# A four-layer transformer chain on one core: how the first feed-forward quantises the last layer's weights, and where the second attention's weights are prepared

### What is the reference?

```python
# 2: first feed-forward; w = lut[idx], 1376 inner columns
h = silu(x @ gate.T) * (x @ up.T)
y = h @ down.T
# 3: second attention; the four query heads of a group are summed against one key,
# scores = sum_g (x W_Q[g]) k, so that the kernel can add the four W_Q first
scores = einsum('bqgnh,bknh->bnqk', gq, k) / sqrt(d_head)
attn_out = einsum('bqnh,nhd->bqd', einsum('bknh,bnqk->bqnh', v, softmax(causal(scores))), W_O)
# 4: last feed-forward: its weights are quantised, in groups of 64
w = w_fp32.astype(bfloat16)
scale = clip(mean(abs(w_g)), 1e-8)
w_hat = clip(round(w_g / scale), -1, 1) * scale
```

### What was edited?

- The 96 pieces are one sequence over all batches. `PIECES_PER` gives two to an iteration and three to iterations 1, 5 and 8 of each batch, and none to the last two iterations of the last batch.
- TensorE does the first sum behind the gate projection, the second behind the up projection, the third behind the down product. VectorE quantises the first piece ahead of h and the others behind it. ScalarE casts the pieces ahead of the weight split of batch 0.
- The norm writes back into `x`; `xn` and GpSimd's copies (`norm_keep`) are gone from this layer, and its hardware loops over batches are unrolled.
- GpSimd adds the four W_Q into `wq_sum` during the feed-forward, in 24 parts of 256 columns.
- `load_second` is gone. The second attention loads W_K, W_V and W_O into the two halves of `probs`, and splits all four weights in its opening steps; `vT`, `m32` and `o32` lie in `wq_sum`.

```diff
+THREE = (1, 5, 8)
+D_QUIET = 2
+PIECES_PER = [2 + (n % IT in THREE) for n in range(B * IT - D_QUIET)]
+PIECES_FROM = [0] + list(itertools.accumulate(PIECES_PER))
+def pieces_of(b, it):
+    n = IT * b + it
+    return list(range(PIECES_FROM[n], PIECES_FROM[n + 1])) if 0 <= n < len(PIECES_PER) else []
...
                 for it in range(IT):
                     w = width(it)
-                    sums(pieces_of(it - 1)[0:1])
+                    pieces = pieces_of(b, it - 1)
...
                     project(s.T[0:w, it % 2, :], 0, it).then_inc(gate_ready, 1)
-                    sums(pieces_of(it - 1)[1:])
+                    sums(pieces[0:1])
                     pe.wait_ge(h_done, IT * b + it)
                     project(s.O[0:w, :], 1, it).then_inc(up_ready, 1)
+                    sums(pieces[1:2])
...
                     if it >= 1:
                         finish(it - 1)
+                    sums(pieces[2:])
                 if after:
-                    transpose_tensor(s, n, xn, b + 1, pe, (2, 3))
+                    transpose_tensor(s, n, rows_of(b + 1), b + 1, pe, (2, 3))
                 finish(IT - 1)
-                sums(pieces_of(IT - 1))
...
+            pool.wait_ge(wq_in, 16)
+            for i in range(WQ_PIECES * (GQ - 1)):
...
+                nc.gpsimd.tensor_tensor(wq_sum[:, cols], wq_sum[:, cols], wq_part[:], ALU.add).then_inc(wq_added, 1)
...
-                    if isinstance(b, int) and b == 0 and it + 2 < IT:
-                        weight_split(it + 2)
                     if after and it == IT - 1:
                         transpose_scalar(s, n, xT, b + 1, act)
-                    for q in pieces_of(it):
+                    for q in pieces_of(b, it):
...
+                    if b == 0 and it + 2 < IT:
+                        weight_split(it + 2)
...
                 for it in range(IT):
                     w = width(it)
-                    for q in pieces_of(it - 1):
+                    pieces = pieces_of(b, it - 1)
+                    for q in pieces[0:1]:
                         quantise(q)
...
+                    if after and it == IT - 1:
+                        transpose_vector(s, n, xT, b + 1, dve, (0, 1))
+                    for q in pieces[1:]:
+                        quantise(q)
                     if after:
-                        norm_between(s, n, xn, b + 1, dve, it - NORM_IT)
+                        norm_between(s, n, rows_of(b + 1), b + 1, dve, it - NORM_IT)
                 if after:
-                    transpose_vector(s, n, xT, b + 1, dve)
-                for q in pieces_of(IT - 1):
-                    quantise(q)
-                dve.wait_ge(n.kept, QT * b + QT)
+                    transpose_vector(s, n, xT, b + 1, dve, (2, 3))
                 dve.wait_ge(down_done, IT * b + IT)
...
+            sp.dma_start(probs[:, 0], s.w_k_d).then_inc(w_in[0], 16)
+            sp.dma_start(probs[:, 1], s.w_v_d).then_inc(w_in[1], 16)
...
+            pool.wait_ge(w_hi, 1)
+            nc.gpsimd.tensor_tensor(w[1][:, 0].rearrange("p k n -> p (k n)"), wq_sum[:],
+                                    w[0][:, 0].rearrange("p k n -> p (k n)").bitcast(F32), ALU.subtract).then_inc(w_lo[0], 1)
...
+            norm_vector(s, n_, lambda t: s.x[:, t, :], s.x[:, 0:QT, :], 0, dve)
             nc.vector.memset(ignore[:], IGNORE).then_inc(consts, 1)
...
             for kt in range(KT):
                 turned_low(0, kt, s.T[:, kt % 2, :])
+            weight_rest(1)
+            weight_rest(2)
             v_split(0)
+            weight_rest(3)
```

More of the change, by code:

```diff
@@ L1 @@
+import itertools
 from contextlib import ExitStack
@@ L999, in transpose_scalar, with transpose_vector @@
         s.nc.scalar.copy(xT[0][:, kt, :], s.T[:, kt % 2, :]).then_inc(n.t_hi, 1)
-def transpose_vector(s, n, xT, b, dve):
-    for kt in range(KT):
+def transpose_vector(s, n, xT, b, dve, tiles=range(KT)):
+    for kt in tiles:
         dve.wait_ge(n.t_hi, KT * b + kt + 1)
@@ L1006, in transpose_vector, with first_ffn @@
                                   ALU.subtract).then_inc(n.t_lo, 1)
-PPB = Q_PIECES // B
 AHEAD = 3
-def pieces_of(it):
-    return range(max(it, 0) * PPB // IT, (it + 1) * PPB // IT)
-def first_ffn(s, whi, wlo):
+THREE = (1, 5, 8)
[5 more added lines that the diff above has]
+    return list(range(PIECES_FROM[n], PIECES_FROM[n + 1])) if 0 <= n < len(PIECES_PER) else []
+WQ_PIECES = 8
+WQ_COLS = KT * D // WQ_PIECES
+def first_ffn(s, whi, wlo, wq_sum):
     nc = s.nc
@@ L1027, in first_ffn @@
         sem = lambda name: s.semaphore(name)
-        n = Norm(nc, ctx, "d", semaphore=sem)
-        xn = sb("d_xn", [P, QT, D])
+        n = Norm(nc, ctx, "d", keeps=False, semaphore=sem)
+        wq_part = sb("d_wq_part", [P, WQ_COLS])
         xT = [sb(f"d_xT_{m}", [P, KT, L], F32R) for m in ("hi", "lo")]
@@ L1060, in first_ffn, with rows_of @@
         q_out = [sem(f"d_q_out{i}") for i in range(2)]
+        wq_in = sem("d_wq_in")
+        wq_part_in = sem("d_wq_part_in")
+        wq_added = sem("d_wq_added")
         block = ctx.enter_context(nc.Block())
+        def rows_of(b):
+            return s.x[:, QT * b:QT * (b + 1), :]
         def width(it):
@@ L1078, in _, with store, load_wq @@
             sp.wait_ge(blocks_cast, 1)
-            def store(b, q):
-                sp.wait_ge(q_done, PPB * b + q + 3)
+            def store(q):
+                sp.wait_ge(q_done, q + 3)
                 stand(s, sp)
[L1083 to L1101, removed]
+                sp.dma_start(s.wq_d[q], q_t[:, q % 2, :]).then_inc(q_out[q % 2], 16)
+            def load_wq(i):
+                g, part = divmod(i, WQ_PIECES)
+                cols = slice(WQ_COLS * part, WQ_COLS * (part + 1))
+                if i > 0:
+                    sp.wait_ge(wq_added, i)
+                sp.dma_start(wq_part[:], s.w_q_d[g + 1].rearrange("p k n -> p (k n)")[:, cols]).then_inc(wq_part_in, 16)
+            for q in range(Q_PIECES):
+                for it in range(IT - AHEAD):
+                    if pieces_of(0, it)[0] == q:
+                        sp.wait_ge(w_hi, it + 1)
+                        load(it + AHEAD)
+                if q == pieces_of(1, 0)[0]:
+                    sp.dma_start(wq_sum[:], s.w_q_d[0].rearrange("p k n -> p (k n)")).then_inc(wq_in, 16)
+                sp.wait_ge(q_cast, q + 1)
+                sp.dma_start(q_raw[:, q % 4, :], s.wt_d[q]).then_inc(q_in[q % 4], 16)
+                if q >= 3:
+                    store(q - 3)
+                i = (q - pieces_of(1, 0)[0]) // 2
+                if q % 2 == 0 and 0 <= i < WQ_PIECES * (GQ - 1):
+                    load_wq(i)
+            for q in range(Q_PIECES - 3, Q_PIECES):
+                store(q)
             for i in range(2):
@@ L1125, in sums @@
                     for q in pieces:
-                        pe.wait_ge(q_scaled, PPB * b + q + 1)
-                        pe.wait_ge(q_cast, PPB * b + q + 5)
+                        pe.wait_ge(q_scaled, q + 1)
+                        pe.wait_ge(q_cast, q + 5)
                         nc.tensor.matmul(s.M[:, 0:QP], blocks[:], q_abs[:, q % 2, :],
@@ L1133, in batch @@
                     w = width(it)
-                    sums(pieces_of(it - 1)[0:1])
-                    if isinstance(b, int) and b == 0:
+                    pieces = pieces_of(b, it - 1)
+                    if b == 0:
                         pe.wait_ge(w_lo, it + 1)
                     project(s.T[0:w, it % 2, :], 0, it).then_inc(gate_ready, 1)
-                    sums(pieces_of(it - 1)[1:])
+                    sums(pieces[0:1])
                     pe.wait_ge(h_done, IT * b + it)
                     project(s.O[0:w, :], 1, it).then_inc(up_ready, 1)
+                    sums(pieces[1:2])
                     if it == 1:
@@ L1145, in batch @@
                         pe.wait_ge(silu_done, IT * b + IT)
-                        transpose_tensor(s, n, xn, b + 1, pe, (0, 1))
+                        transpose_tensor(s, n, rows_of(b + 1), b + 1, pe, (0, 1))
                     if it >= 1:
                         finish(it - 1)
+                    sums(pieces[2:])
                 if after:
-                    transpose_tensor(s, n, xn, b + 1, pe, (2, 3))
+                    transpose_tensor(s, n, rows_of(b + 1), b + 1, pe, (2, 3))
                 finish(IT - 1)
-                sums(pieces_of(IT - 1))
             pe.wait_ge(blocks_cast, 1)
-            transpose_tensor(s, n, xn, 0, pe)
+            transpose_tensor(s, n, rows_of(0), 0, pe)
             batch(0, True)
-            with pe.Fori(1, B - 1) as b:
+            for b in range(1, B - 1):
                 batch(b, True)
@@ L1170, in _ @@
             weight_rest(1)
-            norm_keep(s, n, xn, 0, pool)
             for it in range(2, IT):
                 weight_rest(it)
-            with pool.Fori(1, B) as b:
-                norm_keep(s, n, xn, b, pool)
+            pool.wait_ge(wq_in, 16)
+            for i in range(WQ_PIECES * (GQ - 1)):
```

(78 more changed lines are left out.)

26 lines of the change are left out of this document (11 added, 15 removed).

### What did one profiled run look like?

How to read it: one execution, slowest core, us unless ns; L and a number is a source line. 1 busy time by engine, 2 the same in 40 slices (tenths; PEclk the granted TensorE clock), 3 DMA queues, 4 the chain that set the end, 5 groups by cost and what they waited for, 6 DMA issues and landing times. The chain is left out here.

```text
span 2771.6 us, 38376 instructions
## 1 busy us (share of the span) xinstructions
PE 2477.1 (89%) x12364; PEld 1937.5 (70%) x12364; DVE 1981.5 (71%) x3277; ACT 1566.3 (57%) x3725; POOL 1243.3 (45%) x1100
## 2 busy tenths in 40 slices
PE   4899999999999999999968899994799998799997
PEld 3677777777777777777746677773677776688886
DVE  2788888888888888888866776766476766344544
ACT  2777777777777777777744332322476665442331
POOL 2676676767767667667642200000111111245443
PEclk7999999999999999999989999997899999899999
DMA  3222222222222222222122111113333321210000
GB/s 109 62 51 58 66 54 65 50 54 62 61 63 50 69 51 62 62 50 70 47 96 84 52 46 40 47 46 127 69 69 69 69 58 35 60 32 16 15 0 31
DMA packets 106868, 157.71 MB, mean 57 GB/s; under 512 B 14784, under 2 KB 52160, under 8 KB 105792
## 3 DMA queue, kind: packets, MB, share of 16 engines
q1 hardware_dynamic: 106688, 155.47, 20.7%
HBM read 59.86 MB, written 19.01 MB: 28 GB/s over the span
## 5 line engine op out<-in xcount | busy, mean ns | idle before, releaser
L830 DVE TENSOR_TENSOR b_pT_lo<-T,b_pT_hi 128x512 fp32r<-128x512 f32 x512 | 329.7, 684 | 67.5 <-ACT b_pT_hi L707 64.6
L783 DVE TENSOR_REDUCE b_mx<-S 128x2 f32<-128x1024 f32 x256 | 312.6, 1221 | 86.5 <-PE S L439 85.5
L676 ACT ACTIVATE b_probs<-S,b_nm 128x512 f32<-128x512 f32 x512 | 351.0, 699 | 0.0
L707 ACT CAST b_pT_hi<-T 128x512 fp32r<-128x512 f32 x512 | 275.2, 588 | 44.5 <-PE T L453 41.1
L453 PE MATMUL T<-ident,b_probs 128*128 128x128 f32 x2048 | 272.0, 276 | 18.1 <-ACT b_probs L676 18.1
L453 PEld LDWEIGHTS T<-ident,b_probs 128*128 128x128 f32 x2048 | 240.8, 142 | 62.9 <-ACT b_probs L676 32.4
L470 PE MATMUL O<-b_pT_hi,b_v 128*128 128x512 f32 x512 | 214.2, 418 | 9.6 <-DVE b_pT_lo L830 9.4
L505 POOL TENSOR_TENSOR b_rope_x<-b_rope_x,b_cos 128x512 f32<-128x512 f32 (+1 forms) x98 | 161.5, 1648 | 124.8 <-DVE b_rope_s L811 124.6
L1601 POOL TENSOR_TENSOR e_lo<-e_m,e_hi 128x512 fp32r<-128x512 f32 x32 | 41.4, 1294 | 387.1 <-ACT e_hi L1643 387.1
L470 PE MATMUL O<-b_pT_lo,b_v 128*128 128x512 f32 x512 | 202.5, 396 | 0.0
L439 PE MATMUL S<-b_kl,b_qs 128*128 128x512 f32 x512 | 183.5, 439 | 0.0
(11 more groups left out here) (254 smaller groups left out, 7176.2 us busy)
## 6 DMA issues: line engine op xcount, KB each, us to landing
b_qs<-b_rope_h SPq DMA_DIRECT2D x130, 128.0 KB, 2.3
b_qs<-b_rope_l SPq DMA_DIRECT2D x130, 128.0 KB, 2.3
d_q_raw<-in_w_ternary SPq DMA_DIRECT2D x96, 128.0 KB, 2.0
b_idx<-in_idx SPq DMA_DIRECT2D x33, 260.0 KB, 2.7
b_kh<-b_rope_h SPq DMA_DIRECT2D x66, 128.0 KB, 2.3
b_kl<-b_rope_l SPq DMA_DIRECT2D x66, 128.0 KB, 2.3
w<-b_wsel SPq DMA_DIRECT2D x32, 260.0 KB, 2.0
e_kh<-e_hi SPq DMA_DIRECT2D x64, 128.0 KB, 2.4
```

The lines of the kernel that those rows point to most:

```text
L676: last = nc.scalar.activation(probs[:, h % 2, t, :], s.S[:, 2 * ((st - 1) % 2) + i, :], ACT.Exp, bias=nm[:, h % 2, t:t + 1], scale=SCALE, ...
L707: nc.scalar.copy(pT[0][:, i, :], s.T[:, i, :]).then_inc(t_hi, 1)
L783: nc.vector.reduce_max(mx[:, st % 2, :], s.S[:, 2 * (st % 2):2 * (st % 2) + 2, :], AX.X).then_inc(mx_done, 1)
L830: nc.vector.tensor_tensor(pT[1][:, i, :], s.T[:, i, :], pT[0][:, i, :].bitcast(F32), ALU.subtract).then_inc(t_lo, 1)
```

### How fast was the old version?

| | before |
|---|---|
| median of three runs | 2771.32 us |
| profiled execution, its own time | 2773.4 us |
| span of the profiled execution | 2771.6 us |
| TensorE busy over the span | 2477.1 us (89%) |
| VectorE busy | 1981.5 us (71%) |
| ScalarE busy | 1566.3 us (57%) |
| GpSimd busy | 1243.3 us (45%) |
| TensorE busy, 1668 to 1776 us (inside the first feed-forward) | 102.27 of 108 us, granted clock 0.97 |
| TensorE busy, 1905 to 1925 us (hand-over) | 0.00 of 20 us |
| TensorE busy, 1925 to 1945 us (hand-over) | 1.45 of 20 us |

### Did it help?

The edit saved 1.7% of the run time.

The changed kernel takes 2722.99 us (median of four runs, 2720.65 to 2723.84) against 2770.57 us (2765.83 to 2772.83): a ratio of 0.9829, 95% interval 0.9812 to 0.9846. The profiled execution took 2723.83 us, its span is 2722.0 us.

The account below looks back on a forecast made before the run. The prediction took TensorE to bound the first feed-forward, and VectorE and transfers the hand-over to the second attention, where TensorE stands still. Gains of 30 us at the hand-over and 13 inside made 43: 2728 us, between 2712 and 2745.

Parts of the forecast that it names:

- 30 at the hand-over: Between first feed-forward and second attention: 34.5 us leave the path, about 4.5 are given back, net 30 us gained.
- 13 inside the feed-forward: First feed-forward: of 31 us of TensorE waits for pieces' absolute values, 13 us counted as gained.
- the strongest way to the other side: Feed-forward: later casts and pieces behind h cost TensorE 1.2 us per iteration, 53 us, ending near 2,790 us; slower 0.02.
- Loading, summing and splitting hold 27.8 us: Hand-over, from the output additions' end to the second attention's norm: preparing the weights holds 27.8 us, which leaves the path.
- About 4.5 us are given back: Hand-over: 0.7 us for the barrier, 3.5 for GpSimd's subtraction beside the norm, 0.3 for splits not covered.
- The 0.7 us for the barrier: Hand-over: an estimated 0.7 us given back for the barrier.
- 3.5 us on the norm's four applications: Second attention's norm: GpSimd's 2048-column subtraction, about 4.7 us, runs beside it and costs 3.5 us.
- The quantisation of the last three pieces ahead of the additions, 6.7 us, leaves the path: End of the feed-forward: 6.7 us of VectorE work the output additions do not need is taken out of the last two iterations.
- Sums behind the projections hide most of the 31 us of waits for the absolute values: Feed-forward: TensorE's 31.4 us in 18 waits before a piece's sum are mostly covered by sums behind the projections.
- A third piece waits about 1 us for the second one's scale, twelve times: Feed-forward, twelve three-piece iterations: VectorE writes the second's scale behind h, costing about 1 us each.
- batch 0 loses some 2 us three times to the weights' subtraction: Batch 0: ScalarE's weight split behind the pieces delays GpSimd's 3.50 us subtraction for the next gate projection, some 2 us thrice.

### Why was the prediction right, and where a step was off?

**Forecast and outcome.** I forecast 43 us of gain to 2728 us, range 2712 to 2745: 30 at the hand-over, 13 inside the feed-forward. Measured are 47.6 us, 2722.99 us; by the trace 30.8 at the hand-over, from the feed-forward's last product h to the second attention's first V, and 18.9 inside. The main cause of the gain is that the second attention's weights are no longer loaded, summed and split in a block of their own while TensorE stands still: with that block alone put back the kernel took 2747.46 us, 24.5 us more. The loss that I had named as the strongest way to the other side, 1.2 us in each of the 44 iterations, did not come: TensorE's idle time between the first and the last h fell from 35.0 to 22.1 us.

**Loading, summing and splitting hold 27.8 us.** Right. From the output additions to the norm it was 27.8 us, it is 0.3, and it was 29.2 with the old block put back.

**About 4.5 us are given back.** It was 3.5: near in size, but not in the place. The 0.7 us for the barrier no run shows: all that stands between the additions and the norm is 0.3 us. I had put 3.5 us on the norm's four applications; they took 1.91 us in all, as before, since GpSimd's subtraction had ended when they began. In their place the variance, an instruction on 4 columns, took 3.63 us instead of 0.17, ending with GpSimd's subtraction of 4.49 us, which I had put at 4.7; with the old block put back, and no such subtraction, it took 0.17 us again. That the term came out near is in part luck. The Trainium skill, "SBUF — State Buffer", section "Who interferes with whom", says that VectorE's `tensor_scalar` in a two-port mode and a GpSimd instruction shut each other out for a whole instruction; the trace agrees, with an end at 1891.05 against 1891.02.

**The quantisation of the last three pieces ahead of the additions, 6.7 us, leaves the path.** It does leave the hand-over: with pieces in the last two iterations again, this stretch was 6.7 us longer. But the sum booked it as a gain without its price. In that kernel, with eight three-piece iterations instead of twelve, the feed-forward was 9.6 us shorter. The 6.7 us were paid for by pieces pushed into earlier iterations, in batch 0 above all (6.0 of the 9.6 us).

**Sums behind the projections hide most of the 31 us of waits for the absolute values.** Right, though not as a plain saving: those waits are gone, and others came. The old order of sums and quantisations, with the pieces spread as now, gave 34.2 us of waits ahead of sums instead of 19.5, and 2739.09 us, 16 more. The new order is what lets TensorE carry the leftovers of a batch inside the iterations.

**A third piece waits about 1 us for the second one's scale, twelve times; batch 0 loses some 2 us three times to the weights' subtraction.** As a sum 18 us, for 22.1 measured (19.5 and 2.6), and distributed otherwise: in batches 1 to 3 nine waits make 4.4 us, and in batch 0 three waits of 4.4, 4.7 and 4.0 us make most of it, while the subtraction costs 2.6. Behind each of these three waits the next gate projection ran at half the clock and took 5.1 to 5.4 us. Batch 0 gained nothing, 124.3 us before and 124.2 now. That the waits fell by 12.7 us, so close to the forecast 13, is luck in part: I charged 4 us too few, and I did not count that 3.4 us of waits for the scale before would be replaced too.

**The term that was mis-sized: 13 us inside the feed-forward, measured 18.9.** The waits fell by 12.7 us net. Left out was the clock, 6.2 us. In the kernel before, the third leftover piece of a batch made TensorE wait 0.6 and 2.3 us (0.5 and 2.5 at the first boundary) ahead of the next batch's first gate projection, and that projection then ran for the most part at a granted clock of 0.50, the 1.2 of the two levels of 1.2 and 2.4 GHz: it took 4.4, 5.3 and 5.2 us at the three boundaries instead of 2.9, and at two of them the one behind it took 4.4. From the first h of batch 1 on TensorE is busy 8.6 us less in the changed kernel; in batch 0 it is busy 2.4 us more, with the half clock behind the three long waits told above. With three leftovers put back at the boundaries the projection took 4.2, 5.3 and 4.4 us and the clock of the middle batches fell from 1.00 to 0.97 and 0.98; with two leftovers the wait there was 0.5 us, the projection 2.9 us, the clock 1.00 and the time 2721.72 us. With ScalarE's weight split ahead of the pieces in batch 0, as before, no wait there was over 3.0 us, the clock of batch 0 was 0.97 instead of 0.92, and the feed-forward 3.0 us shorter, though the waits were 1.9 us longer in sum. The Trainium skill, "TensorE: Matmul & The Clock Gate", section "HAM oscillation — how this bites in real kernels", describes a loop that waits between its tiles and starts each of them slowly; the trace agrees, with 5.3 against 2.9 us. What I missed could be read in the trace before, in TensorE's granted clock (0.97 from 1668 to 1776 us, a stretch of dense matmuls).

**What stays open.** How the 18.9 us divide between the boundaries and the order inside an iteration can't be said as a sum: each undone alone gives back 8 and 16 us, because a piece taken from a boundary has to go into an iteration, and costs there by the order that rules there. The 3 us of the late weight split and the 2.9 us of the quiet iterations are read from one trace each; the medians do not separate them. Nor is it shown which wait brings the half clock and which does not: a wait of 2.1 us for the absolute values, one iteration into a batch, was followed by it in batch 1 of the kernel before and not in batch 2.

### What carries over to other kernels?

- A block that only prepares the next stage costs its whole length on the engine that bounds the kernel; spread over a stage with idle engines, it cost at most 1.1 us for 24 small additions and 3.5 for one subtraction that met the norm, where the block had held the path for 27.8.
- A wait of TensorE is priced with what runs behind it: here 2.9 us of waits were followed by a projection that took 2.4 us longer, and of two orders of the weight split the one with 1.9 us more of waits in sum, but none over 3.0 us, was 3.0 us faster by the trace. A granted clock below 1.00 in a stretch of dense matmuls shows where to look.
- Work moved away from a place must be priced where it lands. Here 6.7 us saved at the end came back as 9.6 in the iterations, and only the trace of the undone change shows it, since the total hardly moves.

### What did the runs show of the hardware?

- A VectorE instruction on 128x4 elements took 3.63 us instead of 0.17, from its start to the end of a GpSimd subtraction on 128x2048 that ran beside it; the four aggregations of the statistics just ahead of it, under the same subtraction, took 0.41 us together, as in the kernel before.
- After waits of 0.6 and 2.3 us ahead of two small sums TensorE's granted clock was 0.50 through most of the next 12 matmuls, which took 5.3 us; with a wait of 0.5 us alone it stayed at 1.00 and they took 2.9.
- The same wait did not always have the same effect: after waits of 2.1 us at the same place of two batches the granted clock was 0.50 in one and 1.00 in the other, and behind waits of 4.4 us at one place of batch 0 TensorE's next gate projection took 5.1 us in the changed kernel and 4.2 in the one with the old weight block put back.
